# Second layer of a two-layer sequence block: the next sequence's normalisation among the gate products, the attention products directly behind the last of these

**Profiler page.** How to read it: one execution, slowest core, us unless ns; L and a number is a source line. 1 busy time by engine, 2 the same in 40 slices (tenths; PEclk the granted TensorE clock), 3 DMA queues, 4 the chain that set the end, 5 groups by cost and what they waited for, 6 DMA issues and landing times. The chain is left out here.

```text
span 2006.8 us, 22843 instructions
## 1 busy us (share of the span) xinstructions
PE 1689.8 (84%) x8588; PEld 1121.0 (56%) x8588; DVE 989.7 (49%) x2206; ACT 545.5 (27%) x1180; POOL 747.9 (37%) x948
## 2 busy tenths in 40 slices
PE   4368989797979888888439999999985999999997
PEld 2244646565555656475316666666663555556564
DVE  3447878878887878794541100111103333444422
ACT  3151616243342616131211111111111222222121
POOL 1647565665657485730132333334221101111100
PEclk9679889988989888879569999999997999999999
DMA  3011011111111010200322233333111000000000
GB/s 104 16 22 22 17 48 22 27 43 27 43 27 43 16 43 1 53 17 22 132 88 41 60 79 79 79 84 84 22 21 32 0 22 21 22 22 21 11 0 21
DMA packets 108318, 77.99 MB, mean 39 GB/s; under 512 B 57384, under 2 KB 101424, under 8 KB 108208
## 3 DMA queue, kind: packets, MB, share of 16 engines
q1 hardware_dynamic: 95920, 59.74, 10.4%
q0 software_dynamic: 12288, 16.79, 4.9%
HBM read 51.34 MB, written 25.17 MB: 38 GB/s over the span
## 5 line engine op out<-in xcount | busy, mean ns | idle before, releaser
L383 DVE SCALAR_TENSOR_TENSOR a_firT<-a_v_ch,a_fir_lw,a_firT 128x511 f32<-128x511 f32 (+14 forms) x480 | 349.1, 793 | 0.0
L1519 DVE TENSOR_SCALAR ex_y<-ps,gT 128x256 f32<-128x256 f32 x64 | 31.0, 484 | 409.6 <-PE ps L1474 409.6
L1474 PE MATMUL ps<-ex_w,ex_hT 128*128 128x256 f32 x1024 | 223.5, 379 | 0.0
L1463 PE MATMUL ps<-ex_xT,ex_w 128*128 128x512 f32 x512 | 222.5, 595 | 0.0
L1474 PEld LDWEIGHTS ps<-ex_w,ex_hT 128*128 128x128 f32 x1024 | 194.0, 190 | 29.5 <-issue 3.8
L1429 POOL DMA_INDIRECT acc_dram<-ex_y,idxT x64 | 100.0, 1563 | 294.3 <-DVE ex_y L1519 294.3
L1501 ACT ACTIVATE ex_hT<-ps 128x512 f32<-128x512 f32 x128 | 76.4, 597 | 368.7 <-PE ps L1463 368.7
L1463 PEld LDWEIGHTS ps<-ex_xT,ex_w 128*128 128x128 f32 x512 | 97.9, 191 | 119.9 <-issue 119.5
L1076 PE MATMUL ps<-a_firT,a_w_f 128*128 128x512 f32 x256 | 136.4, 659 | 24.0 <-DVE a_firT L383 24.0
L682 POOL TENSOR_TENSOR a_prod<-a_Yp,a_spare 128x126 f32<-128x126 f32 (+22 forms) x248 | 132.3, 533 | 25.8 <-DMA a_Yp<-y_dram 6.3
L684 POOL TENSOR_TENSOR a_spare<-a_spare,a_prod 128x126 f32<-128x126 f32 (+22 forms) x248 | 112.6, 454 | 19.4
(11 more groups left out here) (275 smaller groups left out, 2940.7 us busy)
## 6 DMA issues: line engine op xcount, KB each, us to landing
ex_w<-in_L_ffn_w SPq DMA_DIRECT2D x16, 1024.0 KB, 8.7
a_xa<-in_L_attn_hidden_states SPq DMA_DIRECT2D x8, 512.0 KB, 4.0
a_xr<-in_L_attn_hidden_states SPq DMA_DIRECT2D x8, 512.0 KB, 4.6
a_Yp<-y_dram SPq DMA_DIRECT2D x16, 256.0 KB, 3.7
acc_dram<-a_xr SPq DMA_DIRECT2D x8, 512.0 KB, 4.4
xn_dram<-a_gxn SPq DMA_DIRECT2D x8, 512.0 KB, 3.2
l_xw<-acc_dram SPq DMA_DIRECT2D x8, 512.0 KB, 3.9
out<-l_xw SPq DMA_DIRECT2D x8, 512.0 KB, 2.9
```

What stands on the lines that cost most here:

```text
L383: nc.vector.scalar_tensor_tensor(out[:, kind, c, s:], v, w[:, c, n - 1 - s:n - s], out[:, kind, c, s:], ALU.mult, ALU.add).then_inc(fir_st ...
L1463: ins = nc.tensor.matmul(ps[:, n % 4, :], w1[j][:, c, f * P:(f + 1) * P], xT[j][:, c, half * 512:(half + 1) * 512], start=c == 0, stop=c = ...
L1474: ins = nc.tensor.matmul(dn_slot(n), hT[half][:, f, (n % 4) * CAP:(n % 4 + 1) * CAP], w2[j][:, f, :], start=f == 0, stop=f == FB - 1)
```

**Old kernel.**

- median of 3 runs: 2010.48 us (2008.94 to 2013.18)
- profiled execution: 2008.6 us, of which the span from first to last instruction is 2006.8 us
- mean granted TensorE clock: 0.914 of full speed
- busy over the span: TensorE 1689.8 us, VectorE 989.7 us, GpSimd 747.9 us, ScalarE 545.5 us
- `layer1`: from 1509 us (first loads of `xw`) to the end

**Reference program.**

```python
x = x + _L1_attn_ref(_layernorm(x), ...)     # linear attention, 16 heads of 16 channels
x = x + _L1_ffn_ref(_layernorm(x), ...)      # silu(gate) * up, then down; hidden size 768

# _L1_attn_ref
qkv = x @ W_qkv;  q, k, v = split(qkv)
q = relu(rmsnorm(q, qn_w));  k = relu(rmsnorm(k, kn_w))
kv = einsum('bhnd,bhne->bhde', k, v)
out = einsum('bhnd,bhde->bhne', q, kv)
out = out / (einsum('bhnd,bhd->bhn', q, k.sum(axis=2)) + EPS_DEN)
out @ W_out + b_out

# _L1_ffn_ref
h = silu(x @ wg.T) * (x @ wu.T)
h @ wd.T
```

**Patch.** On VectorE `norm_x` is split into `norm_stats` (statistics and merges) and `norm_rows` (the write of `xn`, behind waits for the merged mean and for `rstd`). For the next sequence, `norm_stats` moves from behind `hidden(f, 5)` to behind `hidden(f, 2)`, and `norm_rows` to behind `hidden(f, 3)`. In the first step, which has no `hidden`, both stand between the scaling of `ssq` and the wait for the product of k and v. `divide(n, 2)` changes places with `add_y(f, 0, 1)`. On TensorE `attend(n, 0)` and `attend(n, 1)` move ahead of `down(f, 0)`, directly behind `gate_up(f, 5)`, so that `down(f, 0)` and `down(f, 1)` follow each other; `attend(n, 2)` moves between the two `out_T`. GpSimd's, ScalarE's and the sync queue's lists stay as they are, and no instruction is added or taken away.

```diff
-            def norm_x(n):
+            def norm_stats(n):
 
                 dve.wait_ge(x_in[n % 3], 16 * (n // 3 + 1))
                 for t in range(NT):
                     nc.vector.bn_stats(stats[:, t, :], xw[n % 3][:, t, :]).then_inc(stat_done, 1)
                 dve.wait_ge(stat_done, n * NT + NT)
                 merge_stats(nc, dve, stats, mean, var, mean_ready, n)
+
+            def norm_rows(n):
+                dve.wait_ge(mean_ready, (n + 1) * MERGE)
                 dve.wait_ge(rstd_ready, n + 1)
                 dve.wait_ge(xT_ps, n * 2)
                 for t in range(NT):
...
             def step(n, f):
+                nxt = n + 1 if n is not None and n + 1 < B else None
                 if n == 0:
-                    norm_x(0)
+                    norm_stats(0)
+                    norm_rows(0)
                 if f is not None:
                     norm_f(f)
                 if n is not None:
-                    keys(n, 0, 2)
-                if n is not None:
-                    keys(n, 2, 4)
+                    keys(n, 0, 4)
...
                 if f is not None:
-                    for m in range(2, 5):
-                        hidden(f, m)
+                    hidden(f, 2)
+                if nxt is not None:
+                    norm_stats(nxt)
+                if f is not None:
+                    hidden(f, 3)
+                if nxt is not None:
+                    norm_rows(nxt)
+                if f is not None:
+                    hidden(f, 4)
                 if n is not None:
                     dve.wait_ge(kvm_ps, n + 1)
...
                 if f is not None:
                     hidden(f, 5)
-                if n is not None and n + 1 < B:
-                    norm_x(n + 1)
                 if n is not None:
                     dve.wait_ge(rq_ready, n + 1)
                     divide(n, 0)
                     divide(n, 1)
+                    divide(n, 2)
                     if f is not None:
                         add_y(f, 0, 1)
-                    divide(n, 2)
                     add_wo(n, 0)
...
                 if f is not None:
                     gate_up(f, 5)
-                    down(f, 0)
                 if n is not None:
                     pe.wait_ge(kvm_ready, n * 2 + 2)
                     attend(n, 0)
                     attend(n, 1)
                 if f is not None:
+                    down(f, 0)
                     down(f, 1)
                 if n is not None:
                     out_T(n, 0)
+                    attend(n, 2)
                     out_T(n, 1)
-                    attend(n, 2)
                     attend(n, 3)
```

**After the run.** Change in run time: -1.3%.

The kernel after takes 1983.04 us (median of four runs, 1982.58 to 1984.15), the kernel before 2010.74 (four runs, 2008.94 to 2013.18). The ratio is 0.9867 with a 95% interval of 0.9854 to 0.9879: faster by 1.2 to 1.5%. Forecast were 1982.7 us and a gain of 27.8; the medians differ by 27.7. The profiled execution took 1983.39 us, its span is 1981.6.

What follows compares the result with a forecast made beforehand. TensorE was taken to set the pace in the second layer. 6 × 2.53 + 7 × 0.92 + 6.2 = 27.8 us off 2010.48 gave 1982.7 us, range 1981.1 to 1988.2, widened to 1979.6 to 1991.0.

Steps and rivals of the forecast that it cites:

- The wait before `out_T`: TensorE, steps 1 to 6: norm and held divide no longer delay `out_T`; 2.53 us gained a step, low end 2.3.
- The wait before `down(f, 0)`: TensorE, steps 1 to 7: the first two `attend` fill the wait for `hidden(f, 5)`; 0.92 us gained a step.
- the rival in which one wait stays: TensorE must still stop at `down(f, 0)`, so 6.4 us is lost: 1989.1 us; chance 0.11.
- The norm hidden between the gate products: VectorE: the moved norm fits idle time of 2.74 us before each product, delaying nothing; cost zero.
- Step 0, 6.2: First step of the second layer: 4.1 us from an earlier `out_T` plus 2.1 at full clock; ends 3.6 and 6.8.
- so I take it as kept: Step 0: TensorE's granted clock stays full, its gap shrinking from 6.47 to 1.4 us; 2.1 us of the gain.
- The working under the condition: Step 0, from `out_T` to `add_wo(n, 0)`: 3.0 us at full clock instead of 5.17, so 2.1 more gained.
- The rival of a falling clock: Clock falls in step 0 all the same, leaving some 0.5 of the 2.1 us: 1984.3 us; chance 0.12.
- The sum: Whole kernel: 6 × 2.53 + 7 × 0.92 + 6.2 = 27.8 us gained; low ends 22.3, high ends 29.4.

Runs made afterwards that it cites:

- the early transposes: Kernel after, with the transposes of the next sequence's `xn` ahead of the last two output products: 53.75 us a step, one run 1981.85 us.
- the early norm: Kernel after, with sequence 1's norm and bias addition right behind sequence 0's, ahead of the keys: step 0 35.71 us, one run 1985.09 us.

**Why the prediction was right.**

**The wait before `out_T`, 2.53 a step.** Right, shown alone at 58.00 − 55.47 = 2.53. Of its two parts the hold by the bias addition is shown by itself, 1.75; the norm's own time is the rest.

**The wait before `down(f, 0)`, 0.92 a step.** Right: 55.47 − 54.55 = 0.92. The moved `attend` covers `hidden`, and the near tie costs nothing; the rival in which one wait stays is out. The two moves do not simply add up: TensorE's order wins its 0.92 only where the norm has moved, and by itself it won nothing.

**The norm hidden between the gate products.** Right, and with room: 4.0 us more, which push two `hidden` and the masked `kvm`, cost TensorE nothing.

**Step 0, 6.2.** Here a term was mis-sized: 43.31 − 38.05 = 5.26. Up to `out_T` the working holds: from the sums of squares it is 1544.72 − 1534.78 = 9.94, before 14.06 (1546.89 against sums at 1532.83), so 4.12 for the 4.1. The step that failed is "so I take it as kept". The clock fell, 2 us after TensorE had resumed, and from the first `out_T` to the last (which the prediction calls the second last) the gain was 1.14 (6.15 against 7.29) instead of 2.1. The working under the condition was right: where the clock was kept, with the early transposes and with the early norm, the same stretch took 5.15, a gain of 2.14. What was wrong is how the clock was judged, by one gap and by whether it ends before the point at which the clock fell in the old one. TensorE stands still four times in that part of step 0 (1.23, 1.58, 1.38 and 0.32 us), and the clock fell when it was busy again. The rival of a falling clock, given 0.12, is thus what happened in step 0; it had priced the rest at 0.5, and 1.14 remained.

**The sum.** 6 × 3.45 = 20.7 in the steps, as forecast with 6 × 2.53 + 6 × 0.92; step 0 5.26; and 82.67 − 81.47 = 1.20 behind the last sums of squares, forecast 0.92, where the low clock of the last step ended sooner (its first gate products take 3.56 against 3.78). Together 27.15 of 27.8. The 0.28 too much there belongs to no term of the working. The medians' 27.7 also contains what differs ahead of the layer, and what makes that differ stays open. So it is in part luck that the median came within 0.4 us of the forecast: the runs of the kernel before alone lie 4.2 us apart.

**What to carry to other kernels.**

Where one engine sets the pace, price a wait by comparing two stretches of the trace that do the same work with and without it, from start to start. Then look at what the waited-for engine's list has ahead of the result: work that nobody needs yet belongs into that engine's idle time, and so does what this work releases on a third engine. Moving the waiting engine's order alone only gathers the waits, and one long wait can cost more than the short ones.

**What the hardware showed that was not expected.**

- The granted clock can fall when TensorE is busy again. In step 0 it was 1.00 through waits of 1.58 and 1.38 us and fell 2 us after the second, in three of four executions; in the fourth, with the same waits, it held, as it did in two with 0.60 and 1.01. With a wait of 2.2 us before `out_T` four of six alike steps fell to 0.50 and two did not; with waits of 0.78 and 1.31 and 0.78, as before the change, none did. So alike stretches fare differently, and what waits of this length do to the clock can be priced only as a risk. What decides it was not looked for.
- A hold by GpSimd can be moved instead of removed: the 2.35 us of the bias addition cost 1.75 us a step on one instruction of 0.23, and nothing two divides further on, where nobody waits.
- The addition holds more than the divide. In the kernel with the early norm in step 0 the first merge of the statistics, 128x4 with both inputs in SBUF, took 1.11 us where its like takes 0.17, and ended with the addition. Nobody waited for it there. It does not hold everything in SBUF: in the kernel before, the divide's second instruction, a reciprocal from SBUF to SBUF, ran at 1715.28 under the addition and took its usual 0.25. The held merge, VectorE's row and then GpSimd's:

```profile
1524.16 1.11 DVE L84 TENSOR_TENSOR l_mean<-l_stats 128x4 f32<-128x4 f32 x1
```

```profile
1522.90 2.35 POOL L1755 TENSOR_TENSOR l_xw<-l_xw,bout 128x1024 f32<-128x1024 f32 x1 [1.63 <-DVE l_xn L1689]
```
